# Solver phases with another split of expert tiles and another order of hops, output projection and last combination in one block, split parts written in four groups

## The diff under test

1. `TILES`: the four phases of a solver block run 2, 2, 3 and 3 expert tiles instead of 3, 3, 2 and 2.
2. In a hop VectorE first transposes the sums of the next phase and takes their reciprocal (`turn_before`), and then copies its half of the turned rows (`keep_rows`), which came first before. The tensor RT is stored phase by phase.
3. Of the two groups of probabilities that were turned at the end of `attend`, the second is now turned at the start of `solve_block`.
4. `project_and_combine` is one block for the output projection and the last combination. Its loads are issued at its start, batch by batch, with x among them.
5. The split parts are written to the stacks in four groups of 1, 2, 2 and 3 batches instead of three of 2, 3 and 3.
6. 40 of the 64 sends run beside the projection of q, k and v instead of 52; the others run in the first `attend`.

```diff
-TILES = (3, 3, 2, 2)
+TILES = (2, 2, 3, 3)
-SENDS = 52
+SENDS = 40
...
-        GROUPS = ((0, 2), (2, 5), (5, B))
+        GROUPS = ((0, 1), (1, 3), (3, 5), (5, B))
...
             for n in range(B // 2):
+                for b0, b1 in GROUPS:
+                    if b1 == 2 * n + 1:
+                        stack_parts(b0, b1)
                 sp.wait_ge(v_done, 2 * n + 2)
                 sp.dma_start(vT_dram[...], v[...]).then_inc(v_out[n % 2], 16)
                 for b0, b1 in GROUPS:
...
+                    if b1 == 2 * n + 2:
+                        stack_parts(b0, b1)
...
-        RT = sb("RT", [P, SUB, P])
+        RT = sb("RT", [P, NSUB, SUB, SUB])
...
-                for g in range(SUB // TURN):
-                    turn_probs(nc, Ed, ident, bank[g], g)
+                turn_probs(nc, Ed, ident, bank[0], 0)
...
+            turn_probs(nc, Ed, ident, bank[1], 1).then_inc(probs_turned, 1)
             for c in range(NSUB):
                 if c + 1 < NSUB:
                     turn_next(c + 1)
...
+            def turn_before(c):
+                base(nc.vector.transpose(before[:, :, :], RT[:, c, :, :].rearrange("p t q -> p q t")))
+                base(nc.vector.reciprocal(rZ[:, c * SUB:(c + 1) * SUB], before[:, :, HD]))
...
+            def keep_rows(c):
+                ks = slice(c * SUB, (c + 1) * SUB)
+                dve.wait_ge(rows_turned, 2 * c + 2)
+                nc.vector.tensor_copy(rows[ks, 4:8, :, :], wide[ks, half:2 * half].rearrange(...)).then_inc(dve_kept, 1)
...
             for c in range(NSUB):
+                turn_before(c)
+                if c:
+                    keep_rows(c - 1)
                 add_before(c)
                 if c:
                     add_later(c)
...
+def project_and_combine(nc, x, x_dram, s, w, Apos, wt, o_dram, out_dram, stored):
...
+            for b in range(B):
+                ts = slice(b * LT, (b + 1) * LT)
+                for k in range(2):
+                    sp.dma_start(r[k][:, ts, :],
+                                 o_dram[k * T + b * L:k * T + (b + 1) * L].rearrange("(t p) d -> p t d", p=P)).then_inc(in_sems[b], 16)
+                sp.dma_start(x[:, ts, :], x_dram[b].rearrange("(t p) d -> p t d", p=P)).then_inc(in_sems[b], 16)
...
         @block.scalar
         def _(act):
...
             for b in range(B):
                 act.wait_ge(turned, b + 1)
                 nc.scalar.copy(aT[:, b * L:(b + 1) * L], bank[2 + b % 2][:, :]).then_inc(copied, 1)
+                act.wait_ge(in_sems[b], 48)
+                for t in range(b * LT, (b + 1) * LT):
+                    last = nc.scalar.activation(r[0][:, t, :], r[0][:, t, :], ACT.Copy, scale=wt[:, 0, t:t + 1])
+                last.then_inc(scaled, 1)
+                if b:
+                    gate_value(b - 1)
+            gate_value(B - 1)
...
             for b in range(B):
+                dve.wait_ge(scaled, b + 1)
+                for t in range(b * LT, (b + 1) * LT):
+                    last = nc.vector.scalar_tensor_tensor(...)
+                last.then_inc(summed, 1)
                 dve.wait_ge(mm, b + 1)
                 nc.vector.tensor_tensor(s[...], bank[b % 2][...], bd[...], ALU.add).then_inc(read, 1)
+                if b:
+                    close(b - 1)
+            close(B - 1)
```

More of the change, by code:

```diff
@@ L829, in _, with stack_parts @@
             send(pool)
-        GROUPS = ((0, 2), (2, 5), (5, B))
+        GROUPS = ((0, 1), (1, 3), (3, 5), (5, B))
         @block.sync
         def _(sp):
+            def stack_parts(b0, b1):
+                for i, (stack, parts) in enumerate(((q_stack, Q_PARTS), (k_stack, K_PARTS))):
+                    sp.wait_ge(split_done, 2 * (b1 - 1) + i + 1)
+                    for term, p in enumerate(parts):
+                        for hh in range(2):
+                            sp.dma_start(stack[b0:b1, hh, term * HD:(term + 1) * HD].rearrange("b d s t -> (d s) b t"),
+                                         split[64 * hh:64 * hh + 64, i, b0:b1, p, :]).then_inc(stacked, 16)
             for n in range(B // 2):
+                for b0, b1 in GROUPS:
+                    if b1 == 2 * n + 1:
+                        stack_parts(b0, b1)
                 sp.wait_ge(v_done, 2 * n + 2)
@@ L954, in _ @@
             def _(sp):
-                sp.dma_start(RT[:, 0:2, :], w["masks"]).then_inc(c_in, 16)
+                sp.dma_start(RT[:, 0, 0:8, :].rearrange("p (a t) q -> p a (t q)", a=2), w["masks"]).then_inc(c_in, 16)
                 for i in range(2):
@@ L963, in _ @@
                 dve.wait_ge(c_in, 16)
-                nc.vector.tensor_copy(masks[:, :, :], RT[:, 0:2, :])
+                nc.vector.tensor_copy(masks[:, :, :], RT[:, 0, 0:8, :].rearrange("p (a t) q -> p a (t q)", a=2))
             @block.gpsimd
@@ L1155, in _ @@
                     dve.wait_ge(sum_mm, LT * (b + 1))
-                    nc.vector.tensor_copy(RT[:, LT * b:LT * (b + 1), :].rearrange("p u q -> p (u q)"),
-                                          bank[6][:, :]).then_inc(sum_read, 1)
+                    nc.vector.tensor_copy(RT[:, :, LT * b:LT * (b + 1), :].rearrange("p c u q -> p u c q"),
+                                          bank[6][:, :].rearrange("p (u c q) -> p u c q", u=LT, c=NSUB)).then_inc(sum_read, 1)
             if ahead:
@@ L1277, in add_term @@
                 base(nc.vector.tensor_tensor(A[:, :, ts], A[:, :, ts], term[:, :, :].rearrange("p q d -> p d q"), ALU.add))
+            def turn_before(c):
+                base(nc.vector.transpose(before[:, :, :], RT[:, c, :, :].rearrange("p t q -> p q t")))
+                base(nc.vector.reciprocal(rZ[:, c * SUB:(c + 1) * SUB], before[:, :, HD]))
             def add_before(c):
-                qs = slice(c * SUB, (c + 1) * SUB)
-                base(nc.vector.transpose(before[:, :, :], RT[:, :, qs].rearrange("p t q -> p q t")))
-                base(nc.vector.reciprocal(rZ[:, qs], before[:, :, HD]))
                 for g in range(per_sub * c, per_sub * (c + 1)):
                     gs = slice(g * TURN, (g + 1) * TURN)
-                    if c:
-                        dve.wait_ge(probs_turned, g - 1)
+                    if g:
+                        dve.wait_ge(probs_turned, g)
                     nc.vector.tensor_tensor(Pn[:, gs, :], bank[g % 2][:, 0:TURN * SUB].rearrange("p (q k) -> p q k", k=SUB),
@@ L1290, in add_before @@
                 add_term(c, before)
+            def keep_rows(c):
+                ks = slice(c * SUB, (c + 1) * SUB)
+                dve.wait_ge(rows_turned, 2 * c + 2)
+                nc.vector.tensor_copy(rows[ks, 4:8, :, :], wide[ks, half:2 * half].rearrange("p (d g t) -> p d g t", d=4, g=4)).then_inc(dve_kept, 1)
             def add_later(c):
@@ L1315, in _ @@
                         nc.vector.tensor_reduce(A[:, ds, k0 + r], prod[:, ds, 0:r + 1], AX_X, ALU.add).then_inc(row_done, 1)
[L1316 to L1321, removed]
+            keep_rows(NSUB - 1)
+def project_and_combine(nc, x, x_dram, s, w, Apos, wt, o_dram, out_dram, stored):
     bank, ident = w["bank"], w["ident"]
@@ L1327, in project_out @@
         rows = sb("rows_b", [P, 2, LT, P])
-        x_in, w_in, picked = sem("x_in"), sem("wd_in"), sem("picked")
+        r = [sb(f"last_r{k}", [P, NT, D]) for k in range(2)]
+        g = sb("last_g", [P, 2, LT, D])
+        w_in, picked = sem("wd_in"), sem("picked")
+        in_sems = [sem(f"last_in{b}") for b in range(B)]
         turned, copied, mm, read = sem("a_turned"), sem("a_copied"), sem("wd_mm"), sem("wd_read")
+        scaled, summed, silu_done, prod_done, done = (sem("last_scaled"), sem("last_summed"), sem("last_silu"),
+                                                      sem("last_prod"), sem("last_done"))
         block = ctx.enter_context(nc.Block())
@@ L1335, in _ @@
             sp.dma_start(bd[:, :], w["bd"].rearrange("(a d) -> a d", a=1).broadcast_to([P, D])).then_inc(w_in, 16)
-            sp.dma_start(x[:, :, :].rearrange("p (b t) d -> p b t d", b=B),
-                         x_dram.rearrange("b (t p) d -> p b t d", p=P)).then_inc(x_in, 16)
-            sp.wait_ge(x_in, 16)
+            for b in range(B):
[4 more added lines that the diff above has]
+                sp.dma_start(x[:, ts, :], x_dram[b].rearrange("(t p) d -> p t d", p=P)).then_inc(in_sems[b], 16)
+            for b in range(B):
+                sp.wait_ge(done, b + 1)
+                sp.dma_start(out_dram[b].rearrange("(t p) d -> p t d", p=P),
+                             x[:, b * LT:(b + 1) * LT, :]).then_inc(stored, 16)
+            sp.wait_ge(stored, 16 * B)
         @block.gpsimd
@@ L1375, in _, with gate_value @@
         def _(act):
+            def gate_value(b):
+                act.wait_ge(summed, b + 1)
+                if b >= 2:
+                    act.wait_ge(done, b - 1)
+                nc.scalar.activation(g[:, b % 2, :, :], r[1][:, b * LT:(b + 1) * LT, :], ACT.Silu).then_inc(silu_done, 1)
             for b in range(B):
@@ L1378, in _, with close @@
```

(17 more changed lines are left out.)

## The computation

```python
# attention: 16 heads of 8, 512 tokens, 8 batches
qkv = hidden_states @ Wqkv.T + bqkv             # then rotary on 2 of 8
logits = einsum('bhqd,bhkd->bhqk', q, k) * scale
probs = softmax(logits + causal_mask)
L = eye(s) - tril(probs, -1)
rhs = diagonal(probs)[..., None] * v
A = solve_triangular(L, rhs, lower=True)
s = A.reshape(...) @ Wd.T + bd
# experts: top 2 of 8, capacity 1280 rows for each expert
out = cb_weight @ (gelu(rows_e @ c_fc[e]) @ c_proj[e])
x = x + s * silu(out)
```

## Baseline

| what | value |
|---|---|
| time, median of 3 runs | 1415.14 us (1413.89 to 1416.18) |
| profiled execution, its own time | 1412.51 us |
| its span | 1410.7 us |
| busy: TensorE, VectorE, ScalarE, GpSimd | 968.0, 910.4, 466.4, 343.8 us |
| indirect sends of the second layer's rows (L496), 64 | 67.8 us busy, 1060 ns each |
| row operations of the solver (L1309, L1315), 2 x 992 | 179.6 and 174.8 us |

### Profiler output for the unedited kernel

One profiled execution on the slowest core, in us unless ns is written; L12 is line 12 of the kernel. 1 busy time (PEld: TensorE's weight loads), 2 busy tenths in 40 slices (PEclk: granted clock), 3 DMA queues, 4 the chain that ended last, 5 costly groups with the idle time before them and its releaser, 6 DMA issues. The chain is left out here.

```text
span 1410.7 us, 29556 instructions
## 1 busy us (share of the span) xinstructions
PE 968.0 (69%) x10741; PEld 757.8 (54%) x10762; DVE 910.4 (65%) x3559; ACT 466.4 (33%) x1066; POOL 343.8 (24%) x390
## 2 busy tenths in 40 slices
PE   5377599960655058877669877759977749977650
PEld 5165499960521035566545566536656637766540
DVE  5656362216688067788958778968878870067865
ACT  1233244424224003322135321235522128922124
POOL 1277155540057440022300022200002310012220
PEclk9788799995578588878879877879978879977776
DMA  9397588836018855301044210044411015320026
GB/s 221 44 204 213 161 246 234 223 94 179 25 59 250 244 131 144 97 24 28 15 116 123 65 57 26 15 116 118 116 38 43 26 33 174 110 61 26 16 71 179
DMA packets 238256, 153.95 MB, mean 109 GB/s; under 512 B 79936, under 2 KB 221504, under 8 KB 237856
## 3 DMA queue, kind: packets, MB, share of 16 engines
q1 hardware_dynamic: 228960, 133.04, 36.5%
q0 software_dynamic: 9152, 19.02, 4.2%
HBM read 96.76 MB, written 55.24 MB: 108 GB/s over the span
## 5 line engine op out<-in xcount | busy, mean ns | idle before, releaser
L1153 DVE TENSOR_REDUCE mx<-banks 128x1 f32<-128x384 f32 (+3 forms) x352 | 203.2, 634 | 62.9 <-PE banks L1083 51.0
L1309 DVE TENSOR_TENSOR prod<-A,Kst_Pn 128x8 f32<-128x8 f32 (+30 forms) x992 | 179.6, 222 | 0.6
L1315 DVE TENSOR_REDUCE A<-prod 128x4 f32<-128x8 f32 (+30 forms) x992 | 174.8, 217 | 0.0
L1133 ACT ACTIVATE Eoff<-banks 128x256 f32<-128x256 f32 (+2 forms) x192 | 114.9, 598 | 102.5 <-PE banks L1068 93.4
L800 POOL DMA_INDIRECT o_dram<-step_o,step_to x80 | 82.5, 1031 | 263.1 <-ACT step_o L789 250.9
L1066 PE MATMUL banks<-Qexp,Kst_Pn 128*128 128x256 bf16 x640 | 115.0, 282 | 32.7 <-DMA Qmax<-q_stack 25.7
L1079 PE MATMUL banks<-masks,identb 128*128 128x128 bf16 (+2 forms) x352 | 89.6, 255 | 65.2 <-DMA Qmax<-q_stack 55.0
L1135 ACT ACTIVATE Ed<-banks 128x256 f32<-128x256 f32 x256 | 98.1, 383 | 107.6 <-PE banks L1068 107.6
L1258 POOL TENSOR_TENSOR A<-A,Kst_Pn 128x256 f32<-128x256 f32 x16 | 15.8, 990 | 460.2 <-DVE Kst_Pn L1287 460.2
L756 PE MATMUL banks<-step_xT,step_w 128*128 128x256 f32 x320 | 104.6, 484 | 22.8 <-issue 22.3
L1083 PE MATMUL banks<-Kst_Pn,Qmax 128*128 128x128 bf16 (+3 forms) x491 | 116.3, 308 | 0.0
(11 more groups left out here) (191 smaller groups left out, 1784.9 us busy)
## 6 DMA issues: line engine op xcount, KB each, us to landing
Kst_Pn<-k_stack SPq DMA_DIRECT2D x32, 512.0 KB, 4.3
rows_dram<-blank SPq DMA_DIRECT2D x12, 858.0 KB, 11.1
e_w<-in_L_w1T_dram SPq DMA_DIRECT2D x39, 256.0 KB, 3.3
e_w<-in_L_w2T_dram SPq DMA_DIRECT2D x39, 256.0 KB, 3.5
c_r<-o_dram SPq DMA_DIRECT2D x32, 256.0 KB, 5.3
Qmax<-q_stack SPq DMA_DIRECT2D x64, 96.0 KB
Qexp<-q_stack SPq DMA_DIRECT2D x64, 96.0 KB
Kst_Pn<-k_stack SPq DMA_DIRECT2D x16, 384.0 KB, 4.3
```

The costliest lines, as they stand in the source:

```text
L1133: nc.scalar.activation(Eoff[:, n % 4, 0:I, :, :].rearrange("p j h q -> p (j h q)"), big[n % n_big][:, 0:I * 2 * P], ACT.Exp, scale=scale)
L1153: nc.vector.tensor_reduce(out, logits, AX_X, ALU.max, negate=True).then_inc(max_done, 1)
L1309: nc.vector.tensor_tensor(prod[:, ds, 0:r + 1], A[:, ds, k0:k0 + r + 1], Pn[:, c * SUB + r:c * SUB + r + 1, 0:r + 1].broadcast_to([P, HD / ...
L1315: nc.vector.tensor_reduce(A[:, ds, k0 + r], prod[:, ds, 0:r + 1], AX_X, ALU.add).then_inc(row_done, 1)
```

## Measured

The edit hardly moved the run time (-0.47%).

The changed kernel takes 1409.06 us (median of 15 runs, 1402.64 to 1416.02); the kernel before, in the same series, 1415.14 us (15 runs). The ratio is 0.9953, with a 95% interval of 0.9936 to 0.9970. It is faster, by about 6 us and not by the 36 us that were forecast, and it lies outside the range.

The account below looks back on a forecast made before the run. The prediction saw a chain of short stages, one engine working while others wait. Minus 15, minus 10.5, plus 1, minus 11.5, minus 5 and plus 4 were summed to minus 37, giving 1379 us, range 1370 to 1391.

Parts of the forecast that it names:

- Tile split: Solver phases: waits for TensorE go from the first two, the third takes part back; net 3.9 us per block, minus 15.
- the fourth should hide its third tile: Solver block's fourth phase: it has no turning of probabilities, so its added third expert tile should cost nothing.
- Order of the hop: Solver hops: transpose and reciprocal ahead of the copy start later sums perhaps 0.5 us later, VectorE free earlier; plus 1 us.
- Entry of the solver blocks: Solver block starts: one of two groups of TensorE's turning moves beside VectorE's transpose, minus 2.6 us four times, minus 10.5.
- Tail: Output projection and last combination as one block: VectorE starts combining about 1369.5, ends at 1395 or so, minus 11.5 us.
- Projection and sends: q, k, v projection: earlier stack writes and fewer sends, minus 5 us; 12 sends moved to the first logits stage, plus 4.

## Review

### Why the prediction was wrong

The forecast was 1379 us, minus 36; the measured change is minus 6. The main cause is the end of the solver blocks: the third expert tile that the fourth phase now runs sends its rows so late that GpSimd, not VectorE, ends each block. The exits, from the end of VectorE's last copy in a block to the next stage's first transfer, grew from 3.5 to 17.0 us in all, 13.5 us that no term of the sum had. With the tile split alone put back they fell to 3.5 us and the kernel took 1401.24 us, ratio to before 0.9892 instead of 0.9950. With the last send moved into the next block and the old order of the hop, three exits were 0.75, 0.75 and 1.11 us, the first of them with the third tile as late as in the changed kernel, where that exit took 3.84 us. With only the send moved the kernel took 1402.93 us.

Point by point:

- **Tile split (2, 2, 3, 3 for 3, 3, 2, 2), forecast minus 15.** The waits for TensorE in the first two phases did go, and the third phase took one of them, as said: four fewer hops behind three tiles are worth 4 times 3.1 us, 12.5 us. The step that failed is "the fourth should hide its third tile". TensorE and ScalarE hide it (TensorE's last product of that tile ends 2.0 us ahead of the end of VectorE's last copy), but the chain goes on: ScalarE's copy, two sends of 0.97 us, and 2.84 us until the stage can be left. The rows of before had the evidence: a last send that ended 7.1 us ahead of the last copy, and tiles 5.5 us apart. One tile more puts it about level with the copy, and a stage that waits for sends can't then leave in 0.75 us. The split had two more effects that no term had. TensorE, kept busy by the third tile, turned a block's last rows at a granted clock of 1.00 instead of 0.50, which gave 3.5 us in four blocks. And two of the twelve sums of later rows took 7.5 to 7.8 us instead of about 5, which cost 4.8 us.
- **Order of the hop (the passage from a phase's last row to the next one's first), forecast plus 1.** This was mis-sized. The delay of VectorE's copy was put at 0.5 us. The transpose that now goes first takes 1.94 us at the median, with the sums stored phase by phase as without, and the reciprocal 0.35. So the copy starts 2.27 us after the last row and not 1.17, TensorE's sums start 1.1 us later, and VectorE, now early, waits for them (2.10 us in one hop). Behind a two-tile phase the hop went from a mean of 10.4 us in four to 11.8 us in eight: 11 us, which gives nearly all of the split's 12.5 back. Some 6 us of these 11 are the order, 4.8 us the two long sums. With the old order put back the copy stood at 1.14 to 2.01 us, these hops at 10.9 us, the four behind three tiles at 14.5 instead of 13.5, and the kernel at 1400.97 us. With the old split and the new order the hops behind three tiles were 0.7 us shorter than before and those behind two 1.1 us longer. So the order gains where the copy waits anyway, and the split took most such hops away. With the old order and the later send together the kernel took 1396.75 us beside 1411.50 us for the changed kernel on the same chip: the two costs are separate.
- **Entry of the solver blocks, forecast minus 10.5.** Right in mechanism and nearly in size: the four logits stages got 8.9 us shorter. Part went into the block's first transpose, 2.52 us in place of 1.90 in all four; it now runs beside TensorE's turning of 16 blocks of probabilities. That this is the reason was not tried.
- **Tail, forecast minus 11.5.** The tail itself took 39.0 us instead of 48.8, minus 9.8. The mechanism was right, and the forecast's own terms, added up, end at 1396.4 us and not at 1395, which is minus 9.9. VectorE began 8.8 us after the tail's start instead of the 7.7 that was supposed, and its work took 26.2 us instead of 26.9. The tail starts later, by an exit of 5.4 us instead of 1.3, which is counted above.
- **Projection and sends, forecast minus 5 and plus 4.** The projection gained 2.1 us, and the first logits stage lost 6.0: it ended 4.3 us after its 24th send. The term left out the time from a send to the stage's end. Together that is plus 3.9 against minus 1. With 52 sends beside the projection the two stages were 1.2 us shorter. The projection then took 1.0 us more than before, though the writes began 6 to 7 us earlier, as forecast: in that profile the fourth group gained nothing, and the projection's gain came from the sends that left.

What stays open: the run with 52 sends beside the projection gained some 5 us in time, of which its profile explains 1.2 us by those two stages. The rest is in exits that vary as they do in the changed kernel itself: in a second profile of it they summed to 10.0 us and not 17.0, with longer hops. Of the 14.75 us by which both edits together were faster, the two profiles show 4.1 us in hops and 3.3 us in exits.

The Trainium skill, DMA: Bandwidth & Descriptors, section "Anatomy of one DMA — SWDGE (gpsimd) path", gives a DMA of GpSimd's 2.0 us plus its bytes over 436 kB per us. For the 64 KB of one send that makes an estimate of 2.15 us. The trace agrees: from the last send's start at 1157.67 us to the last of its semaphore updates at 1159.90 us it shows 2.23 us. The stage opens 1.57 us later still, at 1161.47; the DRAIN, the instruction with which GpSimd closes the block, ends at 1160.76 and fills 0.86 us of that and the exchange of semaphores between the engines 0.71 us.

### What to carry to other kernels

Before work is moved toward the end of a stage, follow it to its last consumer and not only to the engine that computes it: here a tile that TensorE hides ends in sends, and after the last send the stage stays closed for 2.84 us. In a chain of short steps that passes between two engines, what the other engine waits for comes first, unless the first engine would idle anyway; an idle gap ahead of a copy is no room for a step longer than the gap. Two changes that each look good can meet: here one removed the gaps that the other was to fill. A forecast that adds gains from four places should also ask of each place what else ends the stage once the old reason is gone.

### What the runs showed of the hardware

- **The exit after a send.** In all kernels whose last send came late, the next stage began 2.83 to 2.85 us after that send's end in the first three blocks, twelve cases. GpSimd's closing DRAIN ended 2.13 us after the send, 0.86 us after its landing, and also in the kernel before, where nothing waited for it. In the last block, which waits by a semaphore for all sends to land, it was 4.4 to 4.6 us: the DRAIN started at 1365.19, after the landing at 1364.93, and took 1.69 us more. It doesn't matter how late the send is against VectorE: with the send 1.0, 0.35 or -1.9 us from the last copy the exit was 3.85, 3.2 or 0.93 us.
- **Pauses in a run of small products.** The later sums are 256 products, each with a weight load. TensorE pauses in them without a wait for another engine. The changed kernel's last block has one with two pauses; TensorE's timeline, and the traffic of the instruction queue from 1271 to 1278 us:

```profile
1270.80 1.93 PE L1228 MATMUL banks<-Ed,Apos 32*32 32x32 f32 x126 [1.66 <-DVE Apos L1301]
1274.48 1.93 PE L1228 MATMUL banks<-Ed,Apos 32*32 32x32 f32 x128 [1.76 <-issue]
1277.95 0.31 PE L1228 MATMUL banks<-Ed,Apos 32*32 32x32 f32 x2 [1.54 <-issue]
```
```profile
q8 instruction: 2, 0.03, 2.0%
```

  Two pauses of 1.76 and 1.54 us stand 128 products, 256 instructions, apart, and the sums take 7.5 us; elsewhere one pause makes about 5 us. The granted clock was 0.50, which is 1.2 GHz of the two levels, in this stretch, but also in a hop of 5.4 us in the same block, so the second pause makes the difference and not the clock alone. The Trainium skill, Runtime: NRT & Kernel Launch, section "Instruction fetch mechanics", says that instructions are refilled in blocks of 256 and that crossing a boundary is mostly hidden. The distance of 256 agrees with the trace; in a run of products this small the crossing isn't hidden, but 1.5 to 1.8 us each.

  Two things in the traces tie the pauses to the program's instructions. The two packets of the instruction queue, 16 KB each, ran from 1271.84 to 1273.14 and from 1275.63 to 1276.58, and TensorE went on 1.34 and 1.37 us after their ends. And a pause falls ahead of the same product in every kernel with the same tile split (the 127th and 255th of this run in all six profiles with the new split, the 227th in both with the old one), whatever the hop's order. With the new split three of the twelve runs have such a place between the 113th and the 127th product, and these alone had a second pause, two or three of them in each profile; with the old split none has. That the instructions' place is what makes them long was not tried by an edit of its own.
- **Storage order and the transpose.** VectorE's transpose of 128 x 1024 from on-chip memory took 1.94 us with rows of 32 at a stride of 128 and the same with them side by side; from the matmul banks it takes 1.25 us in both kernels.
